# Down quads a unit apart, rows rounded one chunk a unit, and a seven-slot down weight with early turned rows

## What was changed

Down quads: the two quads of a pair, both handled in the units c = 2 and c = 3 before, are now spread. The load and the store on SyncE's queue are moved to c = 1 and c = 3. GpSimd scales and caps the even quad in c = 2 ahead of the rounding and the odd one at the end of c = 3. ScalarE and VectorE finish the even quad at the end of c = 2 and the odd one inside the unit c = 0 of the next pair, after the first silu and after the second join.

Rounding: GpSimd rounds one chunk of the pair before in each unit, and SyncE stores it there, where it was two chunks in each of c = 0 and c = 1.

Down weight: wd_d is stored slot by slot, and WD is seven tiles in seven places. The first turned rows (hqT0) and slots 0 and 1, 4, 3, 5 lie in regions of the gate and up weights of the chunks 0, 1 and 3, and are loaded in the program's units 61 and 62; slots 6 and 2 and the second turned rows are loaded after the last gate/up product. The first sums of the down stage (dcombine(0)) are made by VectorE inside the last unit. The rest of the down stage is as before but for the places.

```diff
@@ -67,7 +67,7 @@
     xi_d = nc.dram_tensor("xi_d", [NT * TP, D], F16, kind="Internal").ap()
     xnT_d = nc.dram_tensor("xnT_d", [NT, 128, D], BF16, kind="Internal").ap()
     hq_d = nc.dram_tensor("hq_d", [NT * TP, I], F16, kind="Internal").ap()
-    wd_d = nc.dram_tensor("wd_d", [16, 128, 3584], FP8, kind="Internal").ap()
+    wd_d = nc.dram_tensor("wd_d", [7, 128, 16 * 512], FP8, kind="Internal").ap()
     J_d = nc.dram_tensor("J_d", [2, 8, 128, D], BF16, kind="Internal").ap()
     wt_d = nc.dram_tensor("wt_d", [3, 128], F32, kind="Internal").ap()
     gk_d = nc.dram_tensor("gk_d", [2, D], F32, kind="Internal").ap()
@@ -165,10 +165,11 @@
     dsum = ring("dsum", 2, D, F32, 212.0)
     dout = sb("dout", [128, 3584], FP8, 220.0)
 
-    WD = sb("WD", [128, 16 * 3584], FP8, 20.0)
-    hqT = [sb("hqT0", [128, 2 * I], F16, 76.0), sb("hqT1", [128, 2 * I], F16, 132.0)]
-    Sd = [ring("Sd0", 4, 2048, F16, 92.0), ring("Sd1", 4, 2048, F16, 148.0)]
-    J = [ring("J0", 8, D, BF16, 108.0), ring("J1", 8, D, BF16, 164.0)]
+    WD = [sb("WD%d" % q, [128, 16 * 512], FP8, o)
+          for q, o in enumerate((36.0, 44.0, 116.0, 60.0, 52.0, 68.0, 108.0))]
+    hqT = [sb("hqT0", [128, 2 * I], F16, 20.0), sb("hqT1", [128, 2 * I], F16, 164.0)]
+    Sd = [ring("Sd0", 4, 2048, F16, 76.0), ring("Sd1", 4, 2048, F16, 148.0)]
+    J = [ring("J0", 8, D, BF16, 92.0), ring("J1", 8, D, BF16, 132.0)]
     xnT = ring("xnT", 4, D, BF16, 124.0)
     V = ring("V", 3, 512, F32, 180.0)
     xd = ring("xd", 3, D, F32, 186.0)
@@ -262,7 +263,7 @@
         ds_summed = sig("ds_summed")
         dq_loaded = sig("dq_loaded")
         do_stored = sig("do_stored")
-        wd_loaded = sigs("wd_loaded", 2)
+        wd_loaded = sigs("wd_loaded", 4)
         hT_loaded = sigs("hT_loaded", 2)
         J_loaded = sigs("J_loaded", 2)
         xd_loaded = sigs("xd_loaded", 3)
@@ -448,51 +449,48 @@
                 sp.wait_ge(qt1.h, 33 + n)
                 sp.wait_ge(qt2.h, 33 + n)
                 sp.wait_ge(qt4.h, 33 + n)
-                do_stored.up(sp.dma_start(out=wd_d[n], in_=dout[:]), 16)
+                do_stored.up(sp.dma_start(out=wd_d[:, :, n * 512:(n + 1) * 512].rearrange("s p n -> p s n"),
+                                          in_=dout.rearrange("p (s n) -> p s n", s=7)), 16)
+
+            def load_wd(i, q):
+                wd_loaded[i].up(sp.dma_start(out=WD[q][:], in_=wd_d[q]), 16)
 
             for u in range(NU):
                 p, c = u // 4, u % 4
                 if c == 0 and p + 1 < NP:
                     load_xiT(sp, p + 1)
-                if c < 2 and p:
-                    for k in range(4):
-                        store_hq(8 * (p - 1) + 4 * c + k)
+                if c == 1 and 5 <= p < 14:
+                    n = 2 * (p - 5)
+                    if n:
+                        store_dquad(n - 1)
+                    if n < 16:
+                        load_dquad(n)
+                if c == 3 and 5 <= p < 13:
+                    n = 2 * (p - 5)
+                    store_dquad(n)
+                    load_dquad(n + 1)
+                if u == 61:
+                    load_hT(sp, 0)
+                    load_wd(0, 0)
+                if u == 62:
+                    sp.wait_ge(p3.h, 2 * 61 + 2)
+                    load_wd(1, 1)
+                    load_wd(2, 4)
+                    load_wd(2, 3)
+                    load_wd(2, 5)
+                if p:
+                    for k in range(2):
+                        store_hq(8 * (p - 1) + 2 * c + k)
                 if u == 19:
                     spread_total(2)
-                if c >= 2 and 5 <= p < 13:
-                    n = 2 * (p - 5) + c - 2
-                    load_dquad(n)
-                    if n:
-                        store_dquad(n - 1)
-                if u == 4 * 13:
-                    store_dquad(15)
-
-
...
-            sp.wait_ge(do_stored.h, 256)
-            for i in range(2):
-                sp.wait_ge(p3.h, 2 * (60 + i) + 2)
-                wd_loaded[i].up(sp.dma_start(
-                    out=WD[:, i * 8 * 3584:(i + 1) * 8 * 3584].rearrange("p (k n) -> p k n", k=8),
-                    in_=wd_d[8 * i:8 * i + 8].rearrange("k p n -> p k n")), 16)
-            load_hT(0)
+
+
+            sp.wait_ge(p3.h, 128)
+            load_wd(3, 6)
+            load_wd(3, 2)
+            load_hT(sp, 1)
             for k in range(8):
                 store_hq(8 * (NP - 1) + k)
-            load_hT(1)
             for p in range(NP):
                 for tile in range(2):
                     t = 2 * p + tile
@@ -504,13 +502,31 @@
                         sp.wait_ge(c21.h, p + 1)
                     y_stored[t % 4].up(sp.dma_start(out=y_h[rows(t), :], in_=ybuf[t % 4]), 16)
                 if p + 2 < NP:
-                    load_hT(p + 2)
+                    load_hT(sp, p + 2)
             for i in range(4):
                 sp.wait_ge(y_stored[i].h, 16 * (NT // 4))
             for i in range(2):
                 sp.wait_ge(j_stored[i].h, 128)
                 sp.wait_ge(hq_stored[i].h, 64 * NP)
                 sp.wait_ge(xi_stored[i].h, 16 * NTB)
+
+        def load_hT(sp, p):
+            if p == 0:
+                sp.wait_ge(p3.h, 2 * 60 + 2)
+                sp.wait_ge(do_stored.h, 256)
+                for i in range(2):
+                    sp.wait_ge(hq_stored[i].h, 16 * 4 * (NP - 2))
+            if p == 1:
+                sp.wait_ge(hq_done.h, 8 * (NP - 1))
+            if p >= 2:
+                sp.wait_ge(d3.h, p - 1)
+            if p == NP - 1:
+                for i in range(2):
+                    sp.wait_ge(hq_stored[i].h, 16 * 4 * NP)
+            for tile in range(2):
+                t = 2 * p + tile
+                out = hqT[p % 2][:, tile * I:(tile + 1) * I].rearrange("p (k n) -> p k n", n=128)
+                hT_loaded[p % 2].up(sp.dma_start_transpose(out=out, in_=hq_d[rows(t), :]), 16)
 
         def load_xiT(sp, p):
             if p == 0:
@@ -687,6 +703,11 @@
                 if j + 2 < 32:
                     dsum_load(j + 2)
 
+            def dquad_keep(n):
+                a.wait_ge(qp2.h, 33 + n)
+                at(a, do_stored, 16 * n)
+                qp3.up(a.activation(dout[:, 0:1536], dst_[:, 0:1536], AF.Identity, bias=negm, saturate=False))
+
             a.wait_ge(cg_done.h, 2)
             for i in range(2):
                 a.wait_ge(j_stored[i].h, 128)
@@ -699,6 +720,8 @@
                 snap(1, sn2, u, 0, p6, ad12)
                 snap(1, sn2, u, 1, p6, ad12)
                 silu(si11, ad11, u, G11, 2 * p)
+                if c == 0 and 6 <= p < 14:
+                    dquad_keep(2 * (p - 6) + 1)
                 snap(2, sn3, u, 0, p7, ad22)
                 snap(2, sn3, u, 1, p7, ad22)
                 if u + 1 < NU:
@@ -715,12 +738,8 @@
                 if 2 <= u < 18:
                     dsum_piece(2 * (u - 2))
                     dsum_piece(2 * (u - 2) + 1)
-                if c >= 2 and 5 <= p < 13:
-                    n = 2 * (p - 5) + c - 2
-                    a.wait_ge(qp2.h, 33 + n)
-                    at(a, do_stored, 16 * n)
-                    qp3.up(a.activation(dout[:, 0:1536], dst_[:, 0:1536], AF.Identity, bias=negm,
-                                      saturate=False))
+                if c == 2 and 5 <= p < 13:
+                    dquad_keep(2 * (p - 5))
 
 
             def load_xT(t):
@@ -994,6 +1013,24 @@
                 v.wait_ge(qt2.h, 33 + n)
                 qt4.up(v.tensor_tensor(ds(6), ds(1), ds(4), ALU.subtract, saturate=False))
 
+            def dcombine(p):
+                x2 = hqT[p % 2]
+                a11, a12, a21, a22 = [x2[:, q * 2048:(q + 1) * 2048] for q in range(4)]
+                s1, s2, s3, s4 = Sd[p % 2]
+                v.wait_ge(hT_loaded[p % 2].h, 32 * (p // 2 + 1))
+                if p >= 2:
+                    v.wait_ge(d3.h, p - 1)
+                if p == 0:
+                    v.wait_ge(p3.h, 126)
+                if p == 1:
+                    v.wait_ge(hq_done.h, 8 * NP)
+                sd_done.up(v.tensor_tensor(s1, a21, a22, ALU.add))
+                v.wait_ge(sd_done.h, 4 * p + 1)
+                sd_done.up(v.tensor_tensor(s2, s1, a11, ALU.subtract))
+                v.wait_ge(sd_done.h, 4 * p + 2)
+                sd_done.up(v.tensor_tensor(s4, a12, s2, ALU.subtract))
+                sd_done.up(v.tensor_tensor(s3, a21, a11, ALU.subtract))
+
             combine(0)
             for u in range(NU):
                 p, c = u // 4, u % 4
@@ -1005,6 +1042,10 @@
                 if c == 0 and p:
                     row_scale(p - 1)
                 joined(u, ad22, 6, p5, sn3, 2, G22, m22, hpart(u, 1, 1))
+                if c == 0 and 6 <= p < 14:
+                    dquad_t(2 * (p - 6) + 1)
+                if u == NU - 1:
+                    dcombine(0)
                 v.wait_ge(p4.h, 2 * u + 2)
                 v.wait_ge(si21.h, u + 1)
                 m21.up(v.tensor_tensor(hpart(u, 1, 0), Pb[2 + u % 2], G21, ALU.mult))
```

(29 more changed lines are left out.)

## The program it belongs to

```python
xn = _layernorm(x)                                   # x: (16, 2048, 1024), weights 1024x1024
query, key_, value = xn @ Wq, xn @ Wk, xn @ Wv
global_query = sum_s(query * softmax(query / 32))    # softmax over the last axis
p = global_query[:, None, :] * key_
global_key = sum_s(p * softmax(p / 32))
attn = query + (global_key[:, None, :] * value) @ Wr
_act_quant(x) = clip(round(x * 127 / max|x| of the row), -128, 127) * max|x| / 127
_weight_quant(w) = clip(round(w / mean|w|), -1, 1) * mean|w|
bit(x, w) = _act_quant(x) @ _weight_quant(w).T       # w_gate, w_up: 4096x1024, w_down: 1024x4096
return x + attn + bit(silu(bit(xn, w_gate)) * bit(xn, w_up), w_down)
```

## Baseline

| | |
|---|---|
| median of 3 runs | 2135.19 us |
| profiled execution | 2120.22 us |
| its span, slowest core | 2118.7 us (cores: 2079.9 to 2118.7) |
| TensorE matmuls busy | 1674.3 us, 79% |
| VectorE busy | 1154.4 us, 54% |
| ScalarE busy | 747.2 us, 35% |
| GpSimd busy | 886.9 us, 42% |
| mean granted TensorE clock, slowest core | 0.913 |

### Profiler output for the unedited kernel

The page is one execution under the profiler, slowest core; times in us unless marked ns, Lnnn a source line. Parts: engine busy times, 40 slices in busy tenths (PEclk is TensorE's granted clock), DMA queues, the critical chain, the costliest instruction groups (busy, mean ns, idle before and its releaser), DMA issues.

```text
span 2118.7 us, 26331 instructions; the slowest of 8 cores (2079.9 to 2118.7 us)
## 1 busy us (share of the span) xinstructions
PE 1674.3 (79%) x7296; PEld 723.2 (34%) x7296; DVE 1154.4 (54%) x1441; ACT 747.2 (35%) x1196; POOL 886.9 (42%) x692
## 2 busy tenths in 40 slices
PE   2355455356668999999888888889946899999998
PEld 0112112122223444444333333334413344444443
DVE  2346566357775566656766666766632334344343
ACT  4345344343440466654444444444510000000000
POOL 2345478435432266657767667667613000000000
PEclk9678677678889999999999999999978999999999
DMA  9889997555657245533232332332185766665662
GB/s 220 244 229 256 182 258 219 179 139 186 239 189 222 81 130 131 149 80 100 99 103 82 107 101 82 101 106 61 52 266 132 174 135 155 159 150 139 159 153 66
DMA packets 306494, 318.61 MB, mean 150 GB/s; under 512 B 211752, under 2 KB 244912, under 8 KB 300208
## 3 DMA queue, kind: packets, MB, share of 16 engines
q1 hardware_dynamic: 281008, 237.23, 41.0%
q10 hardware_dynamic: 25344, 79.70, 13.9%
HBM read 187.90 MB, written 78.65 MB: 126 GB/s over the span
## 4 chain that ended last, share of the span: by engine, by line
PE 46%; DMA 17%; DVE 12%; issue 9%; POOL 6%; SPq 5%; ACT 5%; ACTq 1%; DVEq 0%; POOLq 0%
PE P L1248 24%; PE P L1311 15%; PE P L1319 4%; SPq L484 3%; DMA hqT<-hq_d 3%; PE P L1211 3%; DMA xnTr<-xnT_d 2%; DMA dst<-wd 2%; DMA xi_d<-xi 1%; DMA wcst<-wk 1%; DMA hq_d<-hq 1%; DVE Wall L849 1%; ACT sst L566 1%; DVE dout L990 1%; DVE late L965 1%
## 5 line engine op out<-in xcount | busy, mean ns | idle before, releaser
L1248 PE MATMUL P<-Wall,Sg 128*128 128x512 fp8e4 x2048 | 471.4, 382 | 47.6 <-DVE G L952 32.4
L1248 PE MATMUL P<-Wall,xiT 128*128 128x512 fp8e4 x1536 | 359.8, 383 | 18.6 <-ACT U L673 15.1
L1151 POOL TENSOR_TENSOR hbuf<-hbuf,G 128x512 f32<-128x512 f32 x192 | 243.6, 1279 | 254.0 <-ACT G L677 248.6
L1248 PEld LDWEIGHTS P<-Wall,Sg 128*128 128x128 f16 x2048 | 198.0, 98 | 302.5 <-issue 76.6
L673 ACT COPY U<-P 128x512 f32<-128x512 f32 x384 | 216.8, 587 | 188.1 <-PE P L1248 145.5
L1311 PE MATMUL P<-WD,Sd 128*128 128x512 fp8e4 x1024 | 231.5, 379 | 0.0
L965 DVE TENSOR_REDUCE late<-hbuf 128x2 f32<-128x2048 f32 x64 | 146.2, 2285 | 141.5 <-POOL hbuf L1151 141.2
L1311 PE MATMUL P<-WD,hqT 128*128 128x512 fp8e4 x768 | 177.7, 389 | 56.6 <-DMA hqT<-hq_d 55.8
L1248 PEld LDWEIGHTS P<-Wall,xiT 128*128 128x128 f16 x1536 | 150.4, 99 | 209.2 <-issue 36.6
L677 ACT ACTIVATE G<-G,late 128x512 f32<-128x512 f32 x192 | 139.4, 726 | 215.8 <-DVE G L952 215.4
L752 ACT COPY V<-P 128x512 f32<-128x512 f32 x48 | 28.2, 587 | 525.7 <-PE P L1311 525.7
(11 more groups left out here) (92 smaller groups left out, 1916.3 us busy)
## 6 DMA issues: line engine op xcount, KB each, us to landing
hq_d<-hq SPq DMA_DIRECT2D x128, 256.0 KB, 2.6
xbuf<-x SPq DMA_DIRECT2D x32, 512.0 KB, 11.7
sst<-wg ACTq DMA_DIRECT2D x32, 512.0 KB, 8.9
sst<-wu ACTq DMA_DIRECT2D x32, 512.0 KB, 8.1
qst<-wg SPq DMA_DIRECT2D x16, 1024.0 KB, 9.3
qst<-wu SPq DMA_DIRECT2D x16, 1024.0 KB, 6.1
dsum<-wd ACTq DMA_DIRECT2D x32, 512.0 KB, 4.9
dst<-wd SPq DMA_DIRECT2D x16, 1024.0 KB, 5.9
```

The source lines that it names most:

```text
L1151: m.up(g.tensor_tensor(h, h, gt, ALU.mult))
L1248: last = te.matmul(ps, lhs[kb], wslot(w, c, kb, s), start=(fresh and kb == 0), stop=(kb == 3), skip_group_check=True)
```

## On the chip

Faster: a run takes 3.0% less time than it did.

The median after is 2075.14 us (5 runs, 2061.68 to 2253.9) against 2134.58 us before (5 runs). The ratio is 0.9695, 95% interval [0.9631, 0.9760], which is 65 us of 2134.58 (2134.58 x 0.0305), 51 to 79 us. Two of the five runs after were disturbed (over 2200 us) and are left out of the ratio.

What follows compares the result with a forecast made beforehand. The prediction took TensorE to bound the kernel in the MLP and the down stage, except at the quad pairs and the down entry. Its terms gave 2135 - 41 - 39 = 2055 us, stated as 2057, with 2036 to 2084 us for 8 times in 10.

Steps and rivals of the forecast that it cites:

- Quads, forecast 41 us: Pairs with down quads: TensorE's 52.8 us of idling mostly goes, 12 us of stalls stay, a gain of 41 us.
- 12 us that were to stay: Stalls left in the quad pairs: GpSimd's odd quad ends near ScalarE's keep, one third-unit chunk is rounded just in time.
- Rounding worth nothing: Gate/up units: rounding one chunk a unit alone gains nothing, since a stretch with two was busy 163.40 of 165.00 us.
- Entry, forecast 39 us: Entry to the down stage: TensorE's waits for turned rows, 52.6 us, shrink to 13 us, a gain of 39 us.
- 13 us that were to stay: Waits left at the down entry: two slots, a turn, the attention matrix and first rows start together after the last product.
- The feared way out: Last units: stores queue behind early loads, GpSimd stalls, 16 quads cost as before plus 7 us: 2142 us; slower by over 1%: 0.01.

## Review

### Why the prediction was right, and where a term failed

The forecast was 2057 us in a range of 2036 to 2084 us; 2075.14 us was measured, 3.05% [2.4, 3.7] faster. Direction and range held. Of its two terms one had the right size, and the other was twice too large.

**The main cause.** TensorE stopped standing idle in two places: the gate/up units fell from 854.7 to 814.1 us (mean of 8 cores), and the 31.5 us between the last gate/up product and the first down product vanished, of which 13.2 us came back as a longer down stretch (528.7 to 541.9 us; 537.4 to 546.3 us in four more profiles with the new entry). The halves need each other. With the quads apart and one chunk rounded a unit, but the old entry, the kernel took 0.9932 of before; with the new entry alone 0.9967; with both 0.9695. In the profiles the three stretches together lost 8.5, 10.7 and 59 us of 1414.9, the first in an execution of 2132.34 us where the median was 2118.6. Apart, the first half lengthens the gap by 18.9 us and the second the gate/up units by 9.9 us, and their down stretches are 13.2 and 11.1 us longer, where the whole change pays 13.2 us once. The link is SyncE's queue, which carries row stores, turns and the down weight in order. One chunk a unit puts the last stores ahead of a weight that is asked for at the end, and the gap grew to 50.4 us; two chunks a unit put four stores behind the early load of turned rows, GpSimd waited 11.74 us, and TensorE 11.22 us. The change avoids both, because the early loads are issued inside the units and only one chunk's two stores can stand behind them: in the changed kernel GpSimd's waits for a store in the last units are 0.75 and 1.32 us on core 5, at most 5.29 us on another, and TensorE doesn't stop there. This is read from the order of the queue and the waits in the traces; no run gave the row stores of the units a queue of their own.

**Quads, forecast 41 us.** Measured 40.6 us, and the same 814.1 us with the quads apart and the rounding spread but the old entry. That the size is right is in part luck. The forecast was the 52.8 us of waits in the pairs with quads on core 5, less 12 us that were to stay; 29.0 us stayed, 25.5 of them 16 waits for ScalarE's copies. What made up for it had no term in the forecast. By the mean of the 8 cores the waits in the units with quads fell by 30.1 us (59.5 to 29.4), those in the other gate/up units by 3.5 us (5.6 to 2.1), and the 3584 matmuls were busy for 6.9 us less (789.3 to 782.4), as the granted clock went from 0.992 to 0.995. That the odd quad would end near the moment when ScalarE keeps its slots was right (ScalarE still waits 2.90 us for it). That the even quad's stall would mostly go was wrong, since VectorE's part of it kept its place ahead of the next join: TensorE waits 1.91 us behind it, where it was 1.90. What went is GpSimd's wait for the quad's load, 45.7 us in the pairs with quads on core 5. The early load and the odd quad's new place weren't run apart, nor the quads apart with two chunks rounded in a unit, so how the gain splits between them is open.

**Rounding worth nothing.** True inside the units: alone it left them at 852.7 us. False for the kernel: alone it made it slower, 1.0063 of before, by a gap of 46.6 us in place of 31.5. And in the whole change it is needed, as the stall of 11.22 us with two chunks a unit and the early turn showed. I judged it by TensorE's busy share in a stretch, and its effect lies in what SyncE may issue when.

**Entry, forecast 39 us.** Measured 18.5 us (31.7 less 13.2). The forecast took the three waits for turned rows at the start of the down stage, 52.6 us on core 5 (three smaller ones add 3.2), less 13 us that were to stay. The step that failed is these 13 us: 33.2 us of waits remain in the down stretch (25.2 before, beside the gap). They are 17.8 us for turned rows, 8.3 us for ScalarE's copies (the first above all), 4.1 us for the second pair's sums and 3.0 us for J. Another 5 us (13.2 less the 8.0 by which the waits grew) is the remaining work of the stretch taking longer; the matmuls after a wait run slower, as below. I had summed only the three waits that the trace of before showed, and taken them away. While TensorE stood still for 28.5 us, J landed and ScalarE issued its loads; with that stop gone these became the next limits, each in its turn. Which limits whom was tested on the changed kernel. Putting ScalarE's first copy ahead of its loads took the wait for its copies from 8.3 to 0.9 us and raised the wait for J from 3.0 to 14.4 us. Moving the last row stores to ScalarE's queue removed the wait for the sums and held its copies instead. Loading the second half of J three pairs later cut the third turn from 25.9 to 18.0 us from issue to landing. So bytes that come at once (243 GB/s at 88% DMA share in the first 43 us) carry part of it; how many us of the stretch that is isn't shown, since the 4.5 us by which it was shorter (537.4 us) aren't told apart from scatter: the same down stage took 539.8 us in another profile, and 537.9 us with only the last stores moved. "DMA: Bandwidth & Descriptors" in the Trainium skill, section "Issuing engines are not separate DMA queues", says that DMAs of all issuing engines run on the same 16 DMA engines and interleave; the trace agrees, as a load from ScalarE's queue slowed a turn from SyncE's. How the 33.2 us split between the issue order and the bytes stays open, since both runs that changed the order created a new wait.

**The feared way out.** The forecast feared that row stores would queue behind the early loads and stall GpSimd's rounding, and that the quads would cost as before. In the last units TensorE stopped for it only with two chunks a unit (11.22 us). In the changed kernel it came later and smaller: the last pair's stores stand behind the second turn, GpSimd waits 23.93 us, and TensorE 4.1 us (mean) for the sums that need its rows.

### What to carry to other kernels

When a long wait is to be removed, list what else finishes during it and when each would be wanted once it is gone; the gain is the distance to the next of them, not the wait. A queue that carries stores and early loads in order ties the pace of the stores to the loads, so a change to either is to be judged by what then stands behind what, and halves of such a change may be worth far less than the whole. A load that isn't needed soon can be kept out of the first crowded microseconds of a stage; here that made a turn land 7.9 us sooner after its issue, and no gain in time was shown.

### What the runs showed of the hardware that was not expected

- A stop of TensorE costs more than its length. In the down stage of core 5, 16 back-to-back matmuls take 3.62 us at a granted clock of 1.00, but 6.43, 5.30 and 5.00 us after waits of 7.87, 2.02 and 5.01 us, so 1.4 to 2.8 us more each. The granted clock of these three stretches is 0.55, 0.68 and 0.72, so they run in part at the lower of the two levels (1.2 GHz). Less waiting doesn't always bring less busy time: the change took 33.6 us of waits and 6.9 us of busy time out of the gate/up units (means), but with only the rounding moved the waits fell by 7.5 us and the busy time rose by 5.7 us.
- A transposing DMA holds the queue that issues it. The second turn's two instructions took 34.40 us of SyncE's queue in the crowded entry, where a later turn's took 14.51 us, and the stores behind them weren't issued until then.
- Short VectorE instructions stretch where GpSimd works beside them. VectorE's subtraction of two 128x512 fp8 tiles takes 0.69 us, and 1.34 us where it lies over GpSimd's rounding; two roundings, otherwise 1.03 us each, take 3.45 us there. The mean over all 16 quads rose from 692 to 1014 ns. It goes with the rounding and not with the quads' place: with only the rounding moved it is 1015 ns, with only the new entry 692 ns. "SBUF — State Buffer" in the Trainium skill, section "SBUF: two separate sides", says that VectorE instructions with two SBUF inputs and GpSimd instructions that read SBUF take one shared port pair as an exclusive lock; both sides being slower here agrees with it.
